# A recurrence stage: two sums moved to TensorE, the logarithm moved to the start of a round, small clears

### What is the reference?

```python
def step(carry, kv_t):
    p, q, o = carry
    kt, vt = kv_t
    no = jnp.maximum(o, u + kt)
    A = jnp.exp(o - no)
    E = jnp.exp(u + kt - no)
    y = (A * p + E * vt) / (A * q + E)
    no2 = jnp.maximum(w + o, kt)
    A2 = jnp.exp(w + o - no2)
    E2 = jnp.exp(kt - no2)
    return ((A2 * p + E2 * vt, A2 * q + E2, no2), y)
...
x = _layernorm(x + _L1_xattn_ref(16, 128, 256, L1_xattn_w, L1_xattn_u, x, ctx_2048), axis=-1)
...
logits = t @ gate_w.T + gate_b
```

### What was edited?

Old share times p, and entering share times v, are no longer added on VectorE, nor the two terms of the denominator on GpSimd: TensorE multiplies each term by the identity and accumulates both in PSUM, where numerator and denominator come out turned, so the transposes of y go. Logarithm and guess move from the end of a round of ScalarE to the start of the next, and are taken in the turned layout. The copies for the gate are set apart in the round, the first square root follows the first of the last two. The clears in front shrink to single columns, and the gate's mean moves from before the rounds into rounds 0 and 1.

```diff
-    enter = room.sb("enter", [P, BG, P])
-    old = room.sb("old", [P, BG, P])
-    num = [room.sb(f"num{j}", [P, BG, P]) for j in range(2)]
-    den1 = room.sb("part", [P, BG, P])
-    den = [room.sb(f"den{j}", [P, BG, P]) for j in range(2)]
+    enter = [room.sb(f"enter{j}", [P, BG, P]) for j in range(2)]
+    old = [room.sb(f"old{j}", [P, BG, P]) for j in range(2)]
+    part_ = [room.sb(f"part{j}", [P, BG, P]) for j in range(2)]
...
-    y = [room.sb(f"y{j}", [P, BG, P]) for j in range(2)]
+    y = room.sb("y", [P, BG, P])
...
-    y_ps = [room.ps([P, BG, P]) for j in range(2)]
+    num_ps, den_ps = (room.ps([P, BG, P]) for j in range(2))
...
-        for r in range(-1, U + 4):
+        for r in range(-1, U + 3):
...
-        u = r - 4
+        u = r - 3
...
                     nc.gpsimd.tensor_tensor(ev[:, :, 1:], ex[i][:, ENTER, :, 1:], v[i][:], ALU.mult).then_inc(ev_ready, 1)
-                    reached(pool, num_ready, r - 1)
-                    nc.gpsimd.tensor_tensor(enter[:], ex[i][:, NEW, :, 1:], v[i][:], ALU.mult).then_inc(enter_ready, 1)
+                    reached(pool, num_made, r - 2)
+                    nc.gpsimd.tensor_tensor(enter[i][:], ex[i][:, NEW, :, 1:], v[i][:], ALU.mult).then_inc(enter_ready, 1)
                     pool.wait_ge(q_ready, r)
-                    nc.gpsimd.tensor_tensor(den1[:], ex[i][:, OLD, :, 1:], qs[:, :, 0:P], ALU.mult).then_inc(den1_ready, 1)
-                    pool.wait_ge(den1_ready, r)
-                    reached(pool, off_ready, r - 2)
-                    nc.gpsimd.tensor_tensor(den[i][:], den1[:], ex[i][:, NEW, :, 1:], ALU.add).then_inc(den_ready, 1)
-
+                    reached(pool, den_made, r - 2)
+                    nc.gpsimd.tensor_tensor(part_[i][:], ex[i][:, OLD, :, 1:], qs[:, :, 0:P], ALU.mult).then_inc(part_ready, 1)
+
+            nc.gpsimd.memset(zeros[:], 0.0).then_inc(zeros_ready, 1)
+            for j in range(2):
+                m = nc.gpsimd.memset(k[j][:, :, 0:1], LOW)
+            m.then_inc(cleared, 1)
+            nc.gpsimd.memset(ev[:, :, 0:1], 0.0)
+            for j in range(2):
+                m = nc.gpsimd.memset(ex[j][:, :, :, 0:1], 0.0)
+            m.then_inc(cleared, 1)
             nc.gpsimd.memset(share[:], 1.0 / D).then_inc(share_ready, 1)
             nc.gpsimd.memset(logits[:], NEG).then_inc(padded, 1)
-            nc.gpsimd.memset(zeros[:], 0.0)
-            nc.gpsimd.memset(ev[:], 0.0)
-            for j in range(2):
-                nc.gpsimd.memset(k[j][:], LOW)
-                m = nc.gpsimd.memset(ex[j][:], 0.0)
-            m.then_inc(cleared, 1)
-            pool.wait_ge(cleared, 1)
+            pool.wait_ge(cleared, 2)
             rounds(pool, work)
...
+            def copy_xr(n):
+                act.wait_ge(x_turned, n + 1)
+                reached(act, l_made, n)
+                nc.scalar.copy(xr[:].rearrange("p c q t -> p (c q t)"), xr_ps[:]).then_inc(xr_copied, 1)
+
             def work(r, c, g):
-                for n in pairs(r):
-                    act.wait_ge(x_turned, n + 1)
-                    reached(act, l_made, n)
-                    nc.scalar.copy(xr[:].rearrange("p c q t -> p (c q t)"), xr_ps[:]).then_inc(xr_copied, 1)
+                first, last = pairs(r) or (None, None)
+                if exists(r - 2):
+                    act.wait_ge(den_made, r - 1)
+                    nc.scalar.activation(logd[:], den_ps, ACT.Ln).then_inc(log_ready, 1)
+                    act.wait_ge(log_ready, r - 1)
+                    reached(act, inv_ready, r - 3)
+                    nc.scalar.activation(guess[c][:], logd[:], ACT.Exp, scale=-1.0).then_inc(guess_ready, 1)
                 if exists(r + 1):
                     i = 1 - c
                     act.wait_ge(turned, r + 2)
                     nc.scalar.copy(k[i][:, :, 1:], k_ps[i][:])
                     reached(act, enter_ready, r)
                     nc.scalar.copy(v[i][:], v_ps[i][:]).then_inc(kv_copied, 1)
+                if first is not None:
+                    copy_xr(first)
+                    if last == B // 2 - 1:
+                        act.wait_ge(norm.stats_ready, B)
+                        nc.scalar.activation(norm.root[:], norm.stats[:, :, 1], ACT.Sqrt,
+                                             bias=eps[:]).then_inc(norm.root_ready, 1)
                 if exists(r):
...
-                    reached(act, num_ready, r - 1)
-                    reached(act, den_ready, r - 1)
+                    reached(act, old_ready, r - 1)
+                    reached(act, part_ready, r - 1)
+                    reached(act, den_made, r - 1)
                     nc.scalar.activation(ex[c][:, :, :, 1:].rearrange("p k b t -> p (k b) t"),
                                          arg[c][:].rearrange("p k b t -> p (k b) t"), ACT.Exp,
                                          scale=-1.0).then_inc(ex_ready, 1)
-                if exists(r - 1):
-                    i = 1 - c
-                    act.wait_ge(den_ready, r)
-                    nc.scalar.activation(logd[:], den[i][:], ACT.Ln).then_inc(log_ready, 1)
-                    act.wait_ge(log_ready, r)
-                    reached(act, inv_ready, r - 2)
-                    nc.scalar.activation(guess[i][:], logd[:], ACT.Exp, scale=-1.0).then_inc(guess_ready, 1)
-
-            act.wait_ge(cleared, 1)
+                if last is not None:
+                    copy_xr(last)
+
+            act.wait_ge(cleared, 2)
             rounds(act, work)
-            act.wait_ge(norm.stats_ready, B)
-            nc.scalar.activation(norm.root[:], norm.stats[:, :, 1], ACT.Sqrt, bias=eps[:]).then_inc(norm.root_ready, 1)
             act.wait_ge(spread_ready, 2)
             nc.scalar.activation(root2[:], spread[:], ACT.Sqrt, bias=eps[:]).then_inc(root2_ready, 1)
 
...
-            def gate_logits(n):
-
...
                 m.then_inc(x_turned, 1)
+
+            def gate_logits(n):
+                pe.wait_ge(centred_ready, 1)
                 pe.wait_ge(xr_copied, n + 1)
...
             def work(r, c, g):
-                for n in pairs(r):
-                    gate_logits(n)
+                if exists(r - 2):
+                    pe.wait_ge(part_ready, r - 1)
+                    reached(pe, off_ready, r - 2)
+                    for n in range(BG):
+                        nc.tensor.matmul(den_ps[:, n], part_[c][:, n], ident[:], start=True, stop=False)
+                        m = nc.tensor.matmul(den_ps[:, n], ex[c][:, NEW, n, 1:], ident[:], start=False, stop=True)
+                    m.then_inc(den_made, 1)
+                    pe.wait_ge(old_ready, r - 1)
+                    pe.wait_ge(enter_ready, r - 1)
+                    reached(pe, y_ready, r - 2)
+                    for n in range(BG):
+                        nc.tensor.matmul(num_ps[:, n], enter[c][:, n], ident[:], start=True, stop=False)
+                        m = nc.tensor.matmul(num_ps[:, n], old[c][:, n], ident[:], start=False, stop=True)
+                    m.then_inc(num_made, 1)
                 if exists(r + 1):
                     i, h = 1 - c, (r + 1) // 2
                     reached(pe, kv_copied, r)
@@ -1878,20 +1898,21 @@
                         nc.tensor.transpose(k_ps[i][:, n], part(X, h, i)[:, n], ident[:])
                         m = nc.tensor.transpose(v_ps[i][:, n], part(ctx, h, i)[:, n], ident[:])
                     m.then_inc(turned, 1)
-                if exists(r - 3):
-                    i = 1 - c
-                    pe.wait_ge(y_ready, r - 2)
-                    reached(pe, added, r - 4)
-                    for n in range(BG):
-                        m = nc.tensor.transpose(y_ps[i][:, n], y[i][:, n], ident[:])
-                    m.then_inc(y_turned, 1)
-
-            pe.wait_ge(share_ready, 1)
-            pe.wait_ge(scaled_ready, 1)
-            for c in range(KC):
-                m = nc.tensor.matmul(l_ps[:, 0:MOE_E], share[:], scaled[:, c], start=(c == 0), stop=(c == KC - 1))
-            m.then_inc(mean_made, 1)
-            pe.wait_ge(centred_ready, 1)
+                if r == 0:
+                    pe.wait_ge(share_ready, 1)
+                    pe.wait_ge(scaled_ready, 1)
+                    for n in range(KC):
+                        m = nc.tensor.matmul(l_ps[:, 0:MOE_E], share[:], scaled[:, n], start=(n == 0), stop=(n == KC - 1))
+                    m.then_inc(mean_made, 1)
+                if pairs(r - 1):
+                    gate_logits(pairs(r - 1)[1])
+                if pairs(r):
+                    turn_rows(pairs(r)[0])
+                    gate_logits(pairs(r)[0])
+                    turn_rows(pairs(r)[1])
+                if r == U + 2:
+                    gate_logits(pairs(r)[1])
...
-                if exists(r - 2):
-                    dve.wait_ge(guess_ready, r - 1)
-                    nc.vector.tensor_tensor(off[:], den[c][:], guess[c][:], ALU.mult).then_inc(off_ready, 1)
-                    dve.wait_ge(off_ready, r - 1)
```

(66 more changed lines are left out.)

### What does the profiler show before the change?

How to read it: one execution, slowest core, us unless ns; L and a number is a source line. 1 busy time by engine, 2 the same in 40 slices (tenths; PEclk the granted TensorE clock), 3 DMA queues, 4 the chain that set the end, 5 groups by cost and what they waited for, 6 DMA issues and landing times. The chain is left out here.

```text
span 1748.4 us, 29874 instructions
## 1 busy us (share of the span) xinstructions
PE 1434.4 (82%) x9238; PEld 1135.3 (65%) x9238; DVE 1125.1 (64%) x2799; ACT 985.9 (56%) x2393; POOL 740.0 (42%) x644
## 2 busy tenths in 40 slices
PE   6889999999999379999968899996932367999980
PEld 5777888888887335555537766664732246999980
DVE  4565666656655567777735543445669875888877
ACT  4767666666666337777663343432456666555551
POOL 3545656665566111111000156651335402666652
PEclk9999999999999669999986899996975556999995
DMA  3111000000000252232104368861000052999967
GB/s 132 49 57 41 1 1 1 1 1 1 1 1 1 61 144 67 74 82 68 48 18 148 105 172 235 226 156 49 1 1 1 0 202 73 277 279 280 280 212 240
DMA packets 83327, 165.58 MB, mean 95 GB/s; under 512 B 11968, under 2 KB 54736, under 8 KB 80880
## 3 DMA queue, kind: packets, MB, share of 16 engines
q1 hardware_dynamic: 67680, 131.87, 24.9%
q0 software_dynamic: 15072, 31.76, 7.0%
q10 hardware_dynamic: 432, 0.20, 0.0%
HBM read 129.75 MB, written 33.51 MB: 93 GB/s over the span
## 5 line engine op out<-in xcount | busy, mean ns | idle before, releaser
L302 POOL TENSOR_TENSOR all_ctx<-all_ctx,A_sin 128x512 f32<-128x512 f32 x128 | 165.5, 1293 | 230.8 <-ACT all_ctx L332 230.8
L841 DVE TENSOR_REDUCE B_negmax<-bank 128x2 f32<-128x512 f32 x256 | 165.4, 688 | 50.7 <-PE bank L763 47.9
L690 ACT ACTIVATE B_pr<-bank 128x512 f32<-128x512 f32 x256 | 147.9, 602 | 69.9 <-PE bank L754 67.7
L331 ACT COPY all_ctx<-bank 64x512 f32<-64x512 f32 x128 | 74.9, 585 | 179.7 <-DVE A_qT L495 176.9
L2334 PE MATMUL bank<-F_t,F_w 128*128 128x128 f32 x1264 | 156.2, 277 | 0.4 <-ACT F_t L2229 0.4
L2334 PEld LDWEIGHTS bank<-F_t,F_w 128*128 128x128 f32 x1264 | 149.6, 194 | 0.8 <-issue 0.8
L763 PE MATMUL bank<-B_KS,B_QS 128*128 128x256 bf16 x512 | 105.1, 292 | 19.6 <-DMA B_QS<-spread 14.0
L185 PE MATMUL bank<-A_xT_hi,A_wqk_hi 128*128 128x512 f32 x256 | 107.4, 420 | 11.2 <-DVE A_wqk_lo L464 11.2
L754 PE MATMUL bank<-B_QS,B_KS 128*128 128x256 bf16 x512 | 99.7, 279 | 11.2 <-DMA B_QS<-B_shift 6.7
L483 DVE RECIPROCAL A_inverse<-A_total 128x4 f32<-128x4 f32 x64 | 11.1, 174 | 151.3 <-ACT all_ctx L359 151.3
L2166 POOL DMA_INDIRECT all_ctx<-rows,F_index x79 | 77.0, 975 | 72.1 <-DVE F_index L2448 48.3
(11 more groups left out here) (423 smaller groups left out, 4225.6 us busy)
## 6 DMA issues: line engine op xcount, KB each, us to landing
F_w<-in_m_wb SPq DMA_DIRECT2D x79, 514.0 KB, 5.0
C_lines<-in_f_wb SPq DMA_DIRECT2D x18, 608.0 KB, 5.4
BC_up<-in_f_wb SPq DMA_DIRECT2D x14, 608.0 KB, 4.6
spread<-B_part SPq DMA_DIRECT2D x16, 384.0 KB, 2.8
c_acc<-C_zero SPq DMA_DIRECT2D x2, 2304.0 KB
BC_down<-in_f_wb SPq DMA_DIRECT2D x7, 608.0 KB, 5.5
all_ctx<-in_wqk SPq DMA_DIRECT2D x16, 256.0 KB, 3.1
F_w_all<-in_m_w SPq DMA_DIRECT2D x1, 4096.0 KB, 12.8
```

The source lines that it names most:

```text
L302: nc.gpsimd.tensor_tensor(to, to, sin[:, None, :].to_broadcast([P, BG, P]), ALU.mult).then_inc(turned[i], 1)
L690: nc.scalar.activation(pr[h % (2 * HB)][:], s_ps[h % 2][:], ACT.Exp).then_inc(p_ready, 1)
L841: nc.vector.tensor_reduce(negmax[:, :, g], m_ps[g % 2][:], AX.X, ALU.max, negate=True).then_inc(max_ready, 1)
```

### How long did it take before?

| what | before |
|---|---|
| median of three runs | 1747.96 us (1744.55 to 1750.63) |
| the profiled execution's own time | 1750.2 us |
| its span | 1748.4 us |
| the recurrence in it, first clear to last logits | 1285.2 to 1412.8 us |
| busy over the span: PE, DVE, ACT, POOL | 1434.4, 1125.1, 985.9, 740.0 us |

### What was expected?

The prediction took VectorE to set the pace of the recurrence, the only part the change acts in. Rounds 12, front 5 and behind 7 us sum to 24 us of 1748, so 1724 us, range 1715 to 1735.

### Did it help?

Run time went down by 1.3%.

The changed kernel takes 1726.4 us (median of four runs, 1723.69 to 1729.81) against 1749.3 us before (1744.55 to 1750.69, the three runs above and a fourth): a ratio of 0.9873 with a 95% interval of 0.9853 to 0.9892. The medians differ by 22.9 us. Its profiled execution, the shortest of the four, took 1723.69 us with a span of 1721.9 us.

The account below looks back on a forecast made before the run.

Parts of the forecast that it names:

- VectorE sets the pace, and TensorE has room: In the recurrence's rounds: VectorE, busy 87.73 of 96.30 us, sets their length; work on TensorE, busy 24.86, is nearly free.
- A round goes from 12.0 to 10.5 us, 12 us in all: In the eight rounds: taking work from VectorE shortens each from about 12.0 to 10.5 us, giving 12 us.
- 1.55 us for the addition on VectorE, and GpSimd's addition ran beside it: In each round: VectorE loses its addition of old and enter, 1.55 us; GpSimd's denominator addition, run beside it, goes too.
- The pass over old may get back part of its 1.58 us: On VectorE in each round: this pass, 1.58 us and slow beside GpSimd, may become somewhat shorter; no size given.
- ScalarE, with its logarithm first, no longer stands waiting for GpSimd's sum: On ScalarE in the rounds: same operations, but no wait for GpSimd's sum in the middle; no size given.
- 5 us in front: Before the rounds: smaller clears and transposes not waiting for the gate's mean start the first scan near 1288.2, not 1293.48.
- 7 us behind: After the rounds: y's transposes behind two pairs of gate work (4.46 us wait) fall, root table loads earlier; 7 us.
- The slow ring: In the rounds: ScalarE waits for TensorE's denominator, then VectorE's gap; 14 us rounds lose 16 us, time 1752; slower: chance 0.02.

### Why the prediction came out right, and where its steps missed

Call the stretch from the first clear to the first scan the head, from there to the last pass over old the rounds, and from there to the logits the tail. The largest part of the 22.9 us is work taken from VectorE, and from GpSimd beside it, as VectorE sets the pace of the recurrence's rounds. With VectorE's addition and GpSimd's made again beside TensorE's sums, the changed kernel took 1735.95 us and not 1726.4; with VectorE's alone made again, 1730.56 us. The two additions so account for 9.6 of the 22.9 us (by the profiled executions, 12.5 of 23.1), and the shorter head for 5.2 us (the kernel before with the new head alone: 1743.82 against 1748.97 us). The rest is 3.4 us of idle time on VectorE in the rounds, and what is left of the tail.

- *VectorE sets the pace, and TensorE has room.* Right. VectorE is busy 78.65 of 83.64 us in the rounds after, 87.73 of 96.30 before. TensorE's busy time there went from 24.86 to 48.91 us at no cost that shows in the rounds; it has one in the tail.
- *A round goes from 12.0 to 10.5 us, 12 us in all.* The sum was right, in part by luck: the rounds fell from 96.33 to 83.64 us, 12.7 us. Seven of the eight additions lie in them, and both kinds account for 9.3 us, as the kernel that makes them again has rounds of 92.9 us. The other 3.4 us had no term in the forecast, whose one price in the rounds was the addition's 1.55 us. They are idle time of VectorE, whose busy time is the same in that kernel and in the kernel before (87.7 us): before, it waited 3.5 us in all for ScalarE's guess; now its quotient stands behind the pass over old and waits for no guess until the last. ScalarE's new order alone left that wait at 3.5 us. VectorE's new order was not run alone, so whether it needs ScalarE's stays open.
- *1.55 us for the addition on VectorE, and GpSimd's addition ran beside it.* The price was right only for both together, and the prediction charged it to VectorE's operation. Made again alone, the addition took 0.69 us; beside GpSimd's addition, 1.55 us. Moving the numerator alone to TensorE was not run.
- *The pass over old may get back part of its 1.58 us.* It did not: 1583 ns after, 1579 before. It runs mostly beside GpSimd's product for the denominator, which stayed.
- *ScalarE, with its logarithm first, no longer stands waiting for GpSimd's sum.* This step failed as a reason. ScalarE waits 8.7 us in the rounds for TensorE's denominator, where it waited 6.4 us for GpSimd's. The kernel before with the logarithm moved alone had a ratio of 1.0005: ScalarE has slack, 68.13 busy of 83.64 us.
- *5 us in front.* Right: the first scan starts 3.29 us after the first clear, before 8.24. Alone it was worth 5.15 us.
- *7 us behind, as y's way back past the gate falls and the root table is loaded earlier.* Both were right, the size was not: 5.4 us. That gate work stood before y's transposes is shown: making it twice lengthened the tail before from 23.0 to 26.4 us, and the new one only from 17.6 to 17.9. From the end of the last y to the end of the last subtraction from X it took 6.0 us before (that subtraction stood at 1402.76, not 1401.91) and takes 0.7 now. From there to the logits it takes 7.7 us where it took 9.4, mostly because the logits no longer wait 1.25 us for the square roots; now they wait for the gate of the last two pairs, one behind the other on TensorE (1.71 and 1.86 us). What the forecast left out is that the last y itself is ready 1.5 us later, 9.1 us after the start of the last pass over old and not 7.6. The logarithm of the last denominator starts 4.4 us after it and not 2.6: TensorE first turns rows for the gate, then waits 0.46 us for VectorE to read the denominator before from the same bank, and its sum takes 2.0 us where GpSimd's addition took 1.5.
- *The slow ring, in which ScalarE waits each round for the denominator from a TensorE at half clock.* It did not close: the granted clock in the rounds rose from 0.56 to 0.78, and ScalarE's waits for the denominator stayed inside its slack.

The profiled spans differ by 26.5 us, 3.4 us more than the recurrence: 2.9 us of that lie in stages in front that weren't touched.

### What carries over to other kernels?

Where one engine is busy nine tenths of a pipelined stretch, count what leaves that engine, and also what leaves the engine that slows it: made again, VectorE's addition cost this kernel 4.2 us, and GpSimd's on top of it 5.4. GpSimd's alone was not run. Another engine's wait inside the stretch was worth nothing here while that engine had slack: ScalarE's 6.4 us for the denominator became 8.7. A sum of two tiles that must be transposed anyway can be taken in PSUM by TensorE, and here that also took y's transposes out of the tail.

### What did the runs show of the hardware?

A VectorE pass over two SBUF tiles can take longer beside GpSimd: the same addition took 0.69 us behind GpSimd's product and 1.55 us beside its addition. The pass for y, with one operand in PSUM, didn't: in the changed kernel it ran its whole length beside one of GpSimd's products in four of eight rounds, and took 691 to 693 ns in all eight. The pass for inv, with both in SBUF, took 1457 ns in the one round in which it ran so, and the subtraction from X, both in SBUF too, up to 832 ns. The Trainium skill says this in "SBUF — State Buffer", section "Who interferes with whom": a VectorE instruction with two SBUF inputs contends with a GpSimd instruction that reads SBUF, and one with at most one such input does not, outside VectorE's two-port modes; the trace agrees by those numbers.

With sixteen matmuls a round in place of four transposes, the granted clock of TensorE in the rounds rose from 0.56 to 0.78 of 2.4 GHz, and in the tail from 0.50 to 0.83. After a wait of 2.95 us for X and four transposes (0.66 us), the last two pairs' gate matmuls were granted 0.55 and 0.50, so 1.2 GHz again, in the first for most of its time, and took 1.71 and 1.86 us; two pairs earlier in the tail, at 2.4 GHz, took 1.04 and 0.96 us.
